# Taking a layer's output gate inside the stage before it, chunk by chunk

## What was changed

In `relu_experts` ScalarE takes silu of chunk k-2 after the copy of chunk k's routing gates, and GpSimd multiplies it by `s` and adds it to `x`; that covers chunks 0 to 6. `gate_and_norm` takes `gate_from=7`, so only the last chunk's silu, product and addition are left in it, and the centering of chunks 0 to 6 no longer waits for an addition.

```diff
--- before.py
+++ after.py
@@ -99,7 +99,7 @@
     return v.rearrange("(c p) -> p c", p=min(P, v.shape[0]))
 
 
-def gate_and_norm(nc, c, x, xn, s=None, g=None, gate=False, norm=True, out=None, affine=None, again=None, loads=(), ahead=(), beside=None):
+def gate_and_norm(nc, c, x, xn, s=None, g=None, gate=False, norm=True, out=None, affine=None, again=None, loads=(), ahead=(), beside=None, gate_from=0):
 
 
 
@@ -132,7 +132,7 @@
             return norm or k % 2 == 1
 
         def before(k):
-            return sum(1 for i in range(k + 1) if on_pool(i) == on_pool(k))
+            return sum(1 for i in range(gate_from, k + 1) if on_pool(i) == on_pool(k))
         with nc.Block() as block:
             @block.scalar
             def _(act):
@@ -157,7 +157,7 @@
                         ins = nc.scalar.activation(rs2[:, k, :], rs2[:, k, :], ACT.Exp, scale=-0.5)
                     ins.then_inc(rooted, 1)
                 if gate:
-                    for k in range(N):
+                    for k in range(gate_from, N):
                         nc.scalar.activation(g[:, cols(k)], g[:, cols(k)], ACT.Silu).then_inc(gated, 1)
                 if norm:
                     for tiles in groups:
@@ -173,9 +173,9 @@
             @block.gpsimd
             def _(pool):
                 if gate:
-                    for k in range(N):
+                    for k in range(gate_from, N):
                         if on_pool(k):
-                            pool.wait_ge(gated, k + 1)
+                            pool.wait_ge(gated, k - gate_from + 1)
                             nc.gpsimd.tensor_tensor(g[:, cols(k)], g[:, cols(k)], s[:, cols(k)], ALU.mult).then_inc(mixed_pool, 1)
                     if beside:
                         pool.wait_ge(mixed_pool, before(N - 1))
@@ -184,7 +184,7 @@
             @block.vector
             def _(dve):
                 def product(k):
-                    dve.wait_ge(gated, k + 1)
+                    dve.wait_ge(gated, k - gate_from + 1)
                     nc.vector.tensor_tensor(g[:, cols(k)], g[:, cols(k)], s[:, cols(k)], ALU.mult).then_inc(mixed_dve, 1)
 
                 def add(k):
@@ -226,8 +226,8 @@
                 @block.tensor
                 def _(pe):
                     def center(k):
-                        if gate:
-                            pe.wait_ge(x_new, k + 1)
+                        if gate and k >= gate_from:
+                            pe.wait_ge(x_new, k - gate_from + 1)
                         if k >= NC:
                             pe.wait_ge(normed, k - NC + 1)
                         nc.tensor.matmul(cen[:, k % NC, :], c["center"][:], x[:, cols(k)], start=True,
@@ -1599,7 +1599,7 @@
         s.barrier()
 
 
-def relu_experts(nc, c, d, weights, src, x2, out):
+def relu_experts(nc, c, d, weights, src, x2, out, x, other):
 
     E, TOPK, W = 32, 4, BANK
     NCH, NT = x2.shape[1] // W, W // P
@@ -1619,8 +1619,8 @@
         sc = s.banks("scores", 1)
         tb = s.banks("gate_T", 1)
         (sel_mm, scored, topped, top_cut, replaced, marked, gated, gate_mm, gate_kept, rows_out, h_mm, h_gated, o_mm, added,
-         *spread_in) = s.sems("sel_mm scored topped top_cut replaced marked gated gate_mm gate_kept rows_out h_mm h_gated o_mm "
-                              "added spread_in0 spread_in1 spread_in2")
+         silued, mixed, x_new, *spread_in) = s.sems("sel_mm scored topped top_cut replaced marked gated gate_mm gate_kept rows_out h_mm h_gated o_mm "
+                              "added silued mixed x_new spread_in0 spread_in1 spread_in2")
 
         def cols(k):
             return slice(k * W, (k + 1) * W)
@@ -1673,6 +1673,10 @@
 
             @block.scalar
             def _(act):
+                def silu(k):
+                    act.wait_ge(added, k + 1)
+                    nc.scalar.activation(out[:, cols(k)], out[:, cols(k)], ACT.Silu).then_inc(silued, 1)
+
                 for k in range(NCH):
                     act.wait_ge(sel_mm, k + 1)
                     if k >= 2:
@@ -1683,6 +1687,18 @@
                     if k >= 2:
                         act.wait_ge(rows_out, 64 * (k - 1))
                     nc.scalar.activation(gate_t[:, k % 2, :], tb[:, 0, 0:P], ACT.Copy).then_inc(gate_kept, 1)
+                    if k >= 2:
+                        silu(k - 2)
+                silu(NCH - 2)
+
+            @block.gpsimd
+            def _(pool):
+                for k in range(NCH - 1):
+                    pool.wait_ge(silued, k + 1)
+                    nc.gpsimd.tensor_tensor(out[:, cols(k)], out[:, cols(k)], other[:, cols(k)], ALU.mult).then_inc(mixed, 1)
+                    pool.wait_ge(mixed, k + 1)
+                    nc.gpsimd.tensor_tensor(x[:, cols(k)], x[:, cols(k)], out[:, cols(k)], ALU.add).then_inc(x_new, 1)
+                pool.wait_ge(x_new, NCH - 1)
 
             @block.vector
             def _(dve):
@@ -1847,7 +1863,7 @@
                 nc.gpsimd.memset(dA[:, i, :, :, :, 0:1], 0.0)
         with Scope(nc, "a3r") as r:
             rt = r.banks("router", 2)
-            gate_and_norm(nc, c, x_res, xn, s_out, spare, gate=True, again=(normed, vec[:, 0:1], vec[:, 1:2]),
+            gate_and_norm(nc, c, x_res, xn, s_out, spare, gate=True, gate_from=xn.shape[1] // BANK - 1, again=(normed, vec[:, 0:1], vec[:, 1:2]),
                           loads=[(vec[:, i:i + 1], column(d[v])) for i, v in enumerate(("ln_g", "ln_b"))],
                           beside={"sems": "weights_in A_exp log_mm", "sync": load_weights, "vector_between": fold_conv,
                                   "scalar": exp_A, "vector_last": negate_A, "pool": constants, "var": rt,
@@ -3580,7 +3596,7 @@
         gate_and_norm(nc, c, g, x2, affine=(vec[:, 2:3], vec[:, 3:4]),
                       ahead=[(selw[:], d["sel_w"]), (keys[:], d["keys"].rearrange("e p n -> p e n")),
                              (vals[:], d["values"].rearrange("e p n -> p e n"))])
-        relu_experts(nc, c, d, weights, g, x2, g)
+        relu_experts(nc, c, d, weights, g, x2, g, x, s)
 
 
 def build(nc, d, out):
```

## The program it belongs to

```python
    s = _L2_attn_ref(xn, L2_attn_qkv, L2_attn_out_w, L2_attn_rpe_bias)
    g = _silu(_L2_ffn_ref(xn, ...))
    x = x + s * g
    xn = _layernorm(x, axis=-1)
    s = _L3_attn_ref(xn, ...)
...
def _L2_ffn_ref(...):
...
            sel = jax.nn.sigmoid(x2 @ sel_w)
            scores, idx = jax.lax.top_k(sel, K)
            gate = (jax.nn.one_hot(idx, E, dtype=sel.dtype) * scores[..., None]).sum(-2)
            h = jax.nn.relu(jnp.einsum('bsd,edh->bseh', x2, keys))
            moe_out = jnp.einsum('bseh,ehd,bse->bsd', h, values, gate)
            return src + moe_out
```

## Where the time went without the edit

| what | value |
|---|---|
| median of 3 runs | 3679.74 us (3677.3 to 3680.46) |
| the profiled execution's own time | 3681.64 us |
| its span | 3679.9 us |
| granted TensorE clock, mean | 0.96 of full speed |
| busy PE / DVE / ACT / POOL | 3315.5 / 2418.6 / 1883.3 / 1724.8 us |
| experts of the third layer, 2100 to 2300 us | PE busy 200.00 of 200.00, DVE 88.12, ACT 2.22, POOL 0.00, clock 1.00 |
| 2487 to 2500 us | PE busy 6.40 of 13.00, DVE 7.04, ACT 6.31, POOL 7.08, clock 0.76 |
| 2500 to 2520 us | PE busy 13.48 of 20.00, DVE 15.80, ACT 19.86, POOL 6.50, clock 0.90 |

### Profiler output for the unedited kernel

The page is one execution under the profiler, slowest core; times in us unless marked ns, Lnnn a source line. Parts: engine busy times, 40 slices in busy tenths (PEclk is TensorE's granted clock), DMA queues, the critical chain, the costliest instruction groups (busy, mean ns, idle before and its releaser), DMA issues. The chain is left out here.

```text
span 3679.9 us, 70058 instructions
## 1 busy us (share of the span) xinstructions
PE 3315.5 (90%) x24448; PEld 2238.3 (61%) x24448; DVE 2418.6 (66%) x5383; ACT 1883.3 (51%) x5083; POOL 1724.8 (47%) x1885
## 2 busy tenths in 40 slices
PE   5899997869999989999998899997999999999676
PEld 2666653647777756666665344444777777777465
DVE  3899852556666646666664344447899999999325
ACT  4777665466666635555555000006767766776123
POOL 2566531337777743333331000002677767777564
PEclk8999998989999999999999899997999999999887
DMA  4888840030000000000001686762553222223423
GB/s 125 229 222 232 227 115 11 1 78 1 2 2 1 2 1 2 2 2 1 2 2 47 143 154 150 152 138 65 120 127 98 79 83 82 82 75 88 130 85 111
DMA packets 314342, 300.54 MB, mean 82 GB/s; under 512 B 74441, under 2 KB 229513, under 8 KB 313738
## 3 DMA queue, kind: packets, MB, share of 16 engines
q1 hardware_dynamic: 309386, 286.58, 31.6%
q0 software_dynamic: 4608, 9.48, 0.8%
HBM read 237.45 MB, written 58.53 MB: 80 GB/s over the span
## 5 line engine op out<-in xcount | busy, mean ns | idle before, releaser
L2417 DVE TENSOR_TENSOR_SCAN a_h<-a_dA,a_dBu_psum 128x512 f32<-128x512 f32 x512 | 594.4, 1201 | 44.4 <-PE a_dBu_psum L1999 35.4
L2302 POOL TENSOR_TENSOR a_h<-a_h,main_g 128x512 f32<-128x512 f32 x256 | 388.4, 1522 | 170.0 <-DVE a_h L2417 168.7
L1247 POOL TENSOR_SCALAR a_probs<-a_probs,a_row_inv 128x128 f32<-128x128 f32 (+1 forms) x512 | 380.0, 763 | 163.0 <-DVE a_row_inv L1210 163.0
L1714 DVE SCALAR_TENSOR_TENSOR m_hidden<-m_h_psum,m_gate_spread 128x512 f32<-128x512 f32 x256 | 176.7, 691 | 263.2 <-PE m_h_psum L1652 250.7
L179 POOL TENSOR_TENSOR main_g<-main_g,main_s 128x512 f32<-128x512 f32 x28 | 44.1, 1607 | 647.9 <-ACT main_g L161 647.9
L1516 POOL TENSOR_TENSOR r_position_q<-r_turned_q 128x512 f32<-128x512 f32 x128 | 159.8, 1270 | 342.8 <-DVE r_turned_q L1561 342.8
L1567 DVE TENSOR_REDUCE r_neg_max<-r_logits_psum 128x2 f32<-128x512 f32 x256 | 169.9, 685 | 215.2 <-PE r_logits_psum L1383 215.2
L1472 ACT ACTIVATE r_probs<-r_logits_psum,r_neg_max 128x256 f32<-128x256 f32 x512 | 235.4, 474 | 139.9 <-DVE r_neg_max L1567 139.9
L1999 PE MATMUL a_dBu_psum<-a_B_diag,a_dt_u_turned 64*128 64x128 f32 x4096 | 298.9, 286 | 7.7 <-DVE a_h L2417 7.0
L1152 ACT ACTIVATE a_probs<-a_logits,a_neg_max 128x128 f32<-128x128 f32 (+1 forms) x512 | 226.7, 446 | 127.0 <-DVE a_neg_max L1196 127.0
L2022 PE MATMUL a_y_psum<-main_ident,a_h 128*128 128x128 f32 x2048 | 277.2, 276 | 13.6 <-POOL a_h L2302 12.3
(11 more groups left out here) (516 smaller groups left out, 7551.5 us busy)
## 6 DMA issues: line engine op xcount, KB each, us to landing
m_gate_spread<-m_gate_rows SPq DMA_DIRECT2D x64, 1024.0 KB, 8.2
main_g<-a_b_c_rows SPq DMA_DIRECT2D x256, 256.0 KB, 3.3
a_band_rows<-main_g SPq DMA_DIRECT2D x64, 512.0 KB, 4.2
a_B<-a_band_rows SPq DMA_DIRECT2D x192, 128.0 KB, 3.4
a_A<-a_band_rows SPq DMA_DIRECT2D x192, 128.0 KB, 3.2
f_x_expert<-f_x_rows SPq DMA_DIRECT2D x16, 322.5 KB, 2.8
f_x_rows<-a_zero SPq DMA_DIRECT2D x16, 320.0 KB, 5.0
f_stage_w<-L_ffn_up_weights SPq DMA_DIRECT2D x9, 512.0 KB, 7.2
```

The lines of the kernel that those rows point to most:

```text
L1247: ins = nc.gpsimd.tensor_scalar(pr[:, h % NPR, tile[t]], pr[:, h % NPR, tile[t]], rinv[:, p % NST, q:q + 1], None, ALU.mult)
L2302: tt(h[:, at, :, :], h[:, at, :, :], Cs[:, r % NCS, :, :], ALU.mult).then_inc(hc_pool, 1)
L2417: nc.vector.tensor_tensor_scan(flat, dA[:, M % NDA, q, k, :, :].rearrange("p n t -> p (n t)"), db[:, 2 * (g % 2) + q, :], 0.0, ALU.mult, A ...
```

## A guess before measuring

TensorE was taken to pace the experts, the gate and then ScalarE the norm. A head 6.4 to 7.2 us shorter, a little off for folding, and 0 to 2 us lost in the experts gave 3673.4 us, range 3669.0 to 3679.0.

## Timing with the edit

New time over old: 0.998, so close to no change.

The changed kernel takes 3672.77 us (median of 15 runs, 3666.77 to 3677.86), the kernel before in the same rounds 3679.66 us (15 runs, 3673.1 to 3684.66). The ratio is 0.998, 95% interval 0.9974 to 0.9987: 6.9 us less, by the interval 4.8 to 9.6 us.

What follows compares the result with a forecast made beforehand.

Steps and rivals of the forecast that it cites:

- The sum: Whole kernel: about 6.3 us less than 3679.7, so 3673.4 us, 0.17% and just under the bound.
- The head: Norm before the last layer: first logarithm at 2494.5 to 2495.3 instead of 2501.74, 6.4 to 7.2 us earlier.
- The table load before the remaining silu: Start of the norm: 1.28 us if needed, first square about 2492.8; if already loaded, 2492.0.
- The rest of ScalarE's chain follows unchanged: Norm after the first logarithm: ScalarE's remaining work keeps its length, so the earlier start carries through.
- a little: Norm's first scaling: VectorE's folding, two rows of 1.42 us behind weight loads, may reach into it; a little taken off.
- The cost in the experts: Experts: added GpSimd operations and 7 silus lie beside TensorE's work, at 0 to 2 us of loss.
- GpSimd's price and its effect: Experts: 14 GpSimd operations of about 1.6 us, 22 us in all, stretching VectorE, which idles over half the stage.
- The rival: Experts: each GpSimd operation holds VectorE, TensorE stands 22 us in all, kernel 3695 us; slower by over 0.2%: chance 0.06.

## Looking back

### Why the prediction was right

The main cause of the outcome is the head of the norm in front of the last layer: the time from the first ScalarE instruction of that stage (gate and norm) to its first logarithm. Before, this was 10.82 us, because of a table load and eight silus on ScalarE and because each chunk passed through GpSimd's product, VectorE's addition and TensorE's centering before it could be squared; with seven chunks' gates taken in the experts it is 3.92 us. Of these 6.90 us, 6.16 reach the matmuls of the last layer's router, which need all eight normed chunks, against 6.9 us (4.8 to 9.6) of the whole kernel. Two runs show that it is this chain and not the work as such. With the silus alone moved the head shrank by 2.0 us, ScalarE then waited 4.58 us for the first centered chunk, the router's matmuls came 1.6 us earlier, and the kernel did not get faster (ratio 1.0006, 0.9998 to 1.0015). With the whole gate moved for only two of eight chunks they already came 2.96 us earlier, about half of 6.16.

Point by point:

- The sum. About 6.3 us less and 3673.4 us were forecast; 6.9 us less and 3672.77 us were measured, a ratio of 0.998, at the bound of 0.2% that the forecast had just below it. The whole kernel's median can't confirm the tenths of the sum. The trace of the stage gives 6.16 us to the router's matmuls, close to the 6.3; that is in part luck, for the head's middle, 6.8 us, was lessened by only 0.5 us for both the folding and the 0 to 2 us allowed for the experts, and it was the folding that took 0.72 and the experts that took nothing.
- The head, forecast 6.4 to 7.2 us shorter: 6.90. The table load before the remaining silu was left open (first square 1.9 or 1.1 us into the stage). The square came at 1.15 us, and without a load, because the experts now end in silu. About 1.0 us of the 6.90, an estimate, is TensorE's clock, which the forecast did not name: from the start of centering to the first square 2.11 us passed before, at a granted clock of 0.50 behind 6.60 us of idling, and 1.13 us after, at 1.00 behind 1.54 us. What such a load was worth was measured alone: with the whole gate kept beside the norm and only the table already there, the logarithm came 1.28 us earlier. The Trainium skill (ScalarE: Activation LUTs, What ACT_TABLE_LOAD costs) gives about 2.66 us for a switch to another set, 1283 ns of it the load. By that, as an estimate, the head would have gained 2.66 us in this run; the trace agrees on the load and shows nothing of the rest, neither there nor between the second square and the logarithm of the changed kernel, where from the end of the one to the start of the other 1.31 us passed with a load of 1.28.
- "The rest of ScalarE's chain follows unchanged": right for the first group (10.47 us from first logarithm to first exponential before, 10.48 after). VectorE's folding of the last layer's convolution weights was expected to cut in "a little" and took 0.72 us: it waited for the last weight load, held the first scaling, and so the centering of the last two chunks, whose squares ScalarE had to await. Folding last gave the 0.72 us back.
- The cost in the experts, forecast 0 to 2 us: 0. With the added work alone, on a scratch tile, and the whole gate still beside the norm, the experts took 383.9 us from the first finished chunk to the last, against 384.0 before, and TensorE was busy throughout.
- The step that missed, without harm to the sum, is GpSimd's price and its effect. It was given 1.6 us an operation and 22 us in all, and was said to stretch VectorE. In the experts an operation took 1.27 us, 17.8 us in all, and VectorE's weighings (its product of a hidden tile with the routing gates, one per expert and chunk) 691 ns, as before; the slowest of the 256 took 693. The 1.6 us of the trace before was the price of two engines in each other's way: eight additions took 12.38 us beside eight products; the one addition left took 0.69 us after its product of 1.27. The addition reads both operands in SBUF, the weighing one in SBUF and one in PSUM. The Trainium skill (SBUF — State Buffer, Who interferes with whom) says that a VectorE instruction with two SBUF inputs contends with a GpSimd instruction that reads SBUF, and that one with at most one SBUF input, outside the modes that use both port pairs, does not. The trace agrees in both halves, 12.38 us for eight additions beside products against 691 ns for a weighing beside products and sums. No run changed the place of the operands alone, so that this is the reason is not shown here.
- The rival, each GpSimd operation holding VectorE and so stopping TensorE, 3695 us, is out: the experts did not grow, and the weighings that TensorE waits for kept their 691 ns.

Two things stay open. The last stretch of the stage, the router's 64 matmuls and the barrier, took 14.21 us before and 13.51 after, which looks like another gain. There is one trace of each kernel. With the gate of at least two chunks moved it took 13.51, 13.18 and 13.72 us; with the gate unmoved or the silus alone moved 14.21, 14.58 and 14.92. The granted clocks there lie between 0.52 and 0.59, and the longer the stretch, the lower the clock. What follows the stage, 1137.2 to 1144.6 us to the end, has the same order, by smaller steps (1137.2, 1141.1 and 1140.3 against 1142.4, 1141.7 and 1144.6). This fits an effect of the change through the clock as well as chance, and no run settles it, so the 0.7 us are not booked to the change.

The other is the whole kernel's time. In each of the four kernels of the experiments the ratio to the kernel before lies above what the trace accounts for up to the router's matmuls, by some 1.5 to 4 us; for the silus alone that is beyond the interval, for the others within it. For the change itself it lies 0.7 us below. No run shows why.

### What to carry to other kernels

Elementwise work that stands between two TensorE stages is worth its whole latency chain, not its busy time: move it into a stage where the engines are free, and move all links of the chain, since the one left behind can hold the next stage, as the products and additions did here. The first chunks bring more than their share, as the consumer works in order: two of seven brought about half here. Then look at what the earlier start runs into: here side work (VectorE's folding of weights) that waits for a load, and that had been hidden under the gate, took back a tenth of the head's gain.

A price read where two engines work side by side is that of the pair; look for the same operation alone before adding it up elsewhere.

### What the runs showed of the hardware

- GpSimd's product of two 128x512 f32 tiles takes 1.27 us alone. Eight of them took 12.53 us, 1.57 each, beside eight of VectorE's additions of the same size, which take 0.69 us alone and took 12.38 us, 1.55 each, there.
- TensorE's granted clock was 0.50, the level of 1.2 GHz, while the first two chunks were centered before, behind 6.60 us in which it had nothing to do, and 1.00, the level of 2.4 GHz, while they were centered after the change, behind 1.54 us. From the start of centering to the first square 2.11 and 1.13 us passed. The silus alone moved gave 2.11 us again, at 0.50 behind 4.61 us.
- A load of ScalarE's table took 1.28 us each time in these stages, and where nothing else held ScalarE, the logarithm behind such a load started 1.31 us (1.30 before the change) behind the end of the square ahead of it.
